# A mixture-of-experts block on one core: search candidates taken off its steps, four experts added back by DMA and four scattered by TensorE

## The edit

1. Search: a step's comparison no longer needs candidates made from the last result. `pre`, the values less each of the 7 digits, is made beside the count, and is compared with the result directly; results are summed up digit by digit.
2. The low parts of gate and up are made by two matmuls a piece (`low_part`, identity times the whole less identity times the high part, 12 pieces of up to 384 columns) and a ScalarE copy, 8 in the search and 4 behind the ranks.
3. Experts 0 to 3 are added by DMA, 4 to 7 scattered. `ST` is no longer turned on TensorE: the slots are transposed once, stored in DRAM, loaded broadcast to 128 partitions (`sr`, 128 x 4096 bf16) and compared with the partition number on VectorE.
4. `y` is weighed in one operation from PSUM, with the bias already multiplied, and the first experts' rows are weighed between the last one-hots; GpSimd issues the first two additions before the last fetch.
5. TensorE's scatter matmuls go part by part, those of the second half partly into the attention's gaps; transposes and scores of the second half come later.

```diff
-CUT = 8
-DE = 5
+LOW = [(0, 3 * c, min(3 * c + 3, 17)) for c in range(6)] + [(1, 3 * c, min(3 * c + 3, 17)) for c in range(6)]
+LOW_AT = 2
+DE = 4
...
+            sp.wait_ge(sr_stored, 16)
+            sp.wait_ge(idx_ready, 6)
+            late = sr_dram.rearrange("o (t e k) -> o t e k", t=T, e=E0)[:, :, DE:E0, :]
+            sp.dma_start(sr[:], late.broadcast_to([P, T, LATE, P])).then_inc(sr_in, 16)
             sp.wait_ge(x_stored, 16)
-            for w, (table, tile, back) in ((1, (s_rows, xb, [s_back] * B)), (0, (x_rows, xs, x_back))):
+            for w, (table, tile) in ((0, (x_rows, xs)), (1, (s_rows, xb))):
                 sp.wait_ge(added[w], 16 * ((DE + 1 - w) // 2))
                 for b in range(B):
                     r = slice(TB * b, TB * b + TB)
-                    sp.dma_start(tile[:, r, :], rows(table)[:, r, :]).then_inc(back[b], 16)
+                    sp.dma_start(tile[:, r, :], rows(table)[:, r, :]).then_inc(x_back[b], 16)
...
-            for e in range(E0):
+            for e in range(7):
                 fetch(e)
-            for e in range(DE):
+            add_rows(0)
+            add_rows(1)
+            fetch(7)
+            for e in range(2, DE):
                 add_rows(e)
...
+            def low_copy(n):
+                j, c0, c1_ = LOW[n]
+                act.wait_ge(low_done, n + 1)
+                a.activation((gate_lo, up_lo)[j][:, P * c0:P * c1_], bank(n % 2, 0, P * (c1_ - c0)), ACT.Copy)\
+                 .then_inc(gate_split, 1)
...
-            def st_copy(e):
-                act.wait_ge(st_done, e - DE + 1)
-                a.activation(ST[:, e - DE].rearrange("p t s -> p (t s)"), bank16(3), ACT.Copy).then_inc(ST_ready, 1)
+            act.wait_ge(sr_done, 1)
+            a.activation(sr16[:], bank(1, 0, P, T * E0), ACT.Copy).then_inc(sr_ready, 1)
+            act.wait_ge(sr_ready, 1)
+            act.dma_start(sr_dram.rearrange("o (r k) -> (o r) k", k=P), sr16[:]).then_inc(sr_stored, 16)
...
+            def low_part(n):
+                j, c0, c1_ = LOW[n]
+                whole, hi = ((gs, gate_hi), (us, up_hi))[j]
+                to, r = bank(n % 2, 0, P * (c1_ - c0)), slice(P * c0, P * c1_)
+                pe.wait_ge(split_hi, j + 1)
+                if n >= 2:
+                    pe.wait_ge(gate_split, n - 1)
+                mm(to, neg_r[:], hi[:, r], start=True, stop=False)
+                mm(to, ident[:], whole[:, r], start=False, stop=True).then_inc(low_done, 1)
...
-                else:
+                elif k < LOW_AT:
                     keep_clock(KEEP["search"], 6)
+                if k >= LOW_AT:
+                    low_part(k - LOW_AT)
...
-            keep_clock(KEEP["ranks"], 3)
+            low_part(8)
+            low_part(9)
+            low_part(10)
+            low_part(11)
...
-            def st_turn(e):
-                pe.wait_ge(pv_sum, 2)
-                if e > DE:
-                    pe.wait_ge(ST_ready, e - DE)
-                for t in range(T):
-                    ins = tr(bank16(3)[:, P * t:P * t + P], S[:, t, e, :], ident16[:])
-                ins.then_inc(st_done, 1)
+            def turn_slots():
+                pe.wait_ge(gate_split, len(LOW))
+                tr(bank(1, 0, P, T * E0), slot[:].rearrange("p t e -> p (t e)"), ident[:]).then_inc(sr_done, 1)
...
             def scatter(b, e):
-                pe.wait_ge(yp_ready, e - DE + 1)
-                for t in range(TB):
-                    for part in range(3):
+                pe.wait_ge(pv_sum, E0)
+                pe.wait_ge(ST_ready, e - DE + 1)
+                for part in range(3):
+                    pe.wait_ge(yp_ready, 3 * (e - DE) + part + 1)
+                    for t in range(TB):
                         ins = mm(bank(3 + b, P * t, P), ST[:, e - DE, TB * b + t, :], yp[:, e - DE, part, :],
                                  start=(e == DE and part == 0 and t == 0), stop=(e == E0 - 1), skip_group_check=True)
                 if e == E0 - 1:
                     ins.then_inc(sc_done, 1)
...
-                if 2 <= e < 2 + E0 - DE:
-                    st_turn(e - 2 + DE)
-                if e == DE + 1:
-                    pe.wait_ge(ST_ready, E0 - DE)
-                    scatter(0, DE)
-            scatter(0, DE + 1)
+                if DE < e < E0 - 1:
+                    scatter(0, e - 1)
+            for e in range(E0 - 2, E0):
+                scatter(0, e)
             scatter(1, DE)
             scatter(1, DE + 1)
-            scatter(0, DE + 2)
-            scatter(1, DE + 2)
...
             turn_x2(0)
-            keep_clock(KEEP["x2"], 6)
+            scatter(1, DE + 2)
             raw_scores(0)
-            turn_x2(1)
-            keep_clock(KEEP["probs"], 6)
-            raw_scores(1)
+            scatter(1, DE + 3)
             keep_clock(KEEP["raw"], 6)
             turn_probs(0)
+            turn_x2(1)
             keep_clock(KEEP["turn"], 6)
             attend_1(0)
+            raw_scores(1)
...
-            def low_weights(n0, n1):
-                for n in range(n0, n1):
-                    j, q = divmod(n, CUT)
-                    whole, hi, lo = ((gs, gate_hi, gate_lo), (us, up_hi, up_lo))[j]
-                    if q == 0:
-                        dve.wait_ge(split_hi, j + 1)
-                    r = slice(CHS * P // CUT * q, CHS * P // CUT * (q + 1))
-                    ins = v.tensor_tensor(lo[:, r], whole[:, r], hi[:, r].bitcast(F32), ALU.subtract)
-                    if q == CUT - 1:
-                        ins.then_inc(gate_split, 1)
             link(v.tensor_scalar(bits[:], pr[:].bitcast(I32), 1, None, ALU.logical_shift_left))
-            link(v.tensor_copy(high[:], halves[:, :, :, 1]))
+            link(v.tensor_scalar(high[:], halves[:, :, :, 1], float(BASE), None, ALU.add))
+            def found(k):
+                return best[:, 2 + k // HALF if k % HALF == 0 else k % 2]
             for k in range(SEARCH):
-                cur, nxt, cnd = best[:, 2 if k == HALF else k % 2], best[:, (k + 1) % 2], cand[:, int(k == HALF)]
+                cur, nxt = found(k), best[:, (k + 1) % 2]
                 if k == HALF:
-                    thr = best[:, k % 2, 0, :].unsqueeze(1).broadcast_to([P, T, E0])
+                    thr = nxt_found.unsqueeze(1).broadcast_to([P, T, E0])
                     link(v.tensor_tensor(above[:], high[:], thr, ALU.subtract))
                     link(v.scalar_tensor_tensor(out=above[:], in0=above[:], scalar=float(ABOVE), in1=low[:], op0=ALU.mult,
                                                 op1=ALU.add))
-                    link(v.tensor_scalar(code[:], above[:], 0.0, 65535.0, ALU.max, ALU.min))
+                    link(v.tensor_scalar(code[:], above[:], float(BASE), 65535.0, ALU.max, ALU.min))
+                half = high if k < HALF else code
+                if k % HALF == 0:
+                    v.tensor_tensor(cmp[:], half[:].unsqueeze(1).broadcast_to([P, NM, T, E0]),
+                                    cand[:, k // HALF].unsqueeze(2).broadcast_to([P, NM, T, E0]), ALU.is_ge)\
+                     .then_inc(cmp_ready, 1)
                 else:
-                    link(v.tensor_tensor(cnd, cur[:, 0, :].unsqueeze(1).broadcast_to([P, NM, E0]),
-                                         digits[:, k % HALF, :].unsqueeze(2).broadcast_to([P, NM, E0]), ALU.add))
-                half = high if k < HALF else code
-                v.tensor_tensor(cmp[:], half[:].unsqueeze(1).broadcast_to([P, NM, T, E0]),
-                                cnd.unsqueeze(2).broadcast_to([P, NM, T, E0]), ALU.is_ge).then_inc(cmp_ready, 1)
+                    v.tensor_tensor(cmp[:], pre[:, k % 2], cur[:, 0, :].unsqueeze(1).unsqueeze(1).broadcast_to([P, NM, T, E0]),
+                                    ALU.is_ge).then_inc(cmp_ready, 1)
                 if k == 0:
-                    dve.wait_ge(l1k_done, 1)
-                    v.tensor_scalar(k1T[:], bank(3, 0, BJ), cl[:, 5:6], None, ALU.add).then_inc(l1k_ready, 1)
-                    v.tensor_scalar(low[:], halves[:, :, :, 0], 0.5, float(FIRST_LO), ALU.mult, ALU.add)
-                if k == 1:
+                    v.tensor_scalar(low[:], halves[:, :, :, 0], 0.5, float(BASE + FIRST_LO), ALU.mult, ALU.add)
+                if k == HALF - 1:
                     dve.wait_ge(l1v_done, 1)
                     v.tensor_tensor(v1[:], bank(4, 0, 2 * P, J).rearrange("p (b d) -> p b d", b=B),
                                     bv_b[0:J].unsqueeze(1).broadcast_to([J, B, P]), ALU.add).then_inc(l1v_ready, 1)
-                if k == 2:
-                    dve.wait_ge(l1m_done, 1)
-                    v.tensor_copy(c1[:], bank(5, 256, BJ))
-                if k == 3:
-                    v.tensor_copy(M1[:], bank(5, 0, BJ)).then_inc(l1m_ready, 1)
-                if k >= 4:
-                    low_weights(k - 4, k - 3)
+                elif k < SEARCH - 1:
+                    link(v.tensor_tensor(pre[:, (k + 1) % 2], half[:].unsqueeze(1).broadcast_to([P, NM, T, E0]),
```

(149 more changed lines are left out.)

59 lines of the change are left out of this document (30 added, 29 removed).

## What the kernel has to compute

```python
def _L0_ffn_ref(x, Ws, bs, W1, b1, W2, b2):      # x is (2, 512, 128), layer-normed
    N, E, k = 1024, 8, 128
    xf = x.reshape(N, D)
    route_prob = jax.nn.softmax(xf @ Ws + bs, axis=-1).T
    route_vals, routes = jax.lax.top_k(route_prob, k)
    xin = xf[routes]
    h = jax.nn.gelu(jnp.einsum('ekd,edf->ekf', xin, W1) + b1[:, None, :])
    out = jnp.einsum('ekf,efd->ekd', h, W2) + b2[:, None, :]
    out = out * route_vals[..., None]
    return jnp.zeros((N, D)).at[routes.reshape(-1)].add(out.reshape(-1, D))

x = x + _L0_xattn_ref(ctx_1024, _layernorm(x), ...)
x = x + _L0_ffn_ref(_layernorm(x), ...)          # F = 512
x = x + _L1_xattn_ref(_layernorm(x), ctx_1024, ...)
x = x + _L1_ffn_ref(_layernorm(x), ...)          # 32 experts of 64, four chosen, and a shared one
```

## Baseline

| what | value |
|---|---|
| median of 3 runs | 235.94 us (235.88 to 236.77) |
| profiled execution, its own time | 236.17 us |
| profiled execution, span of the core | 233.7 us |
| busy: PE / DVE / ACT / POOL | 210.4 / 177.3 / 115.4 / 115.8 us |
| chain that ended last: PE / DVE / DMA / POOL | 55% / 24% / 7% / 5% |

### Its profile

How to read it: one execution, slowest core, us unless ns; L and a number is a source line. 1 busy time by engine, 2 the same in 40 slices (tenths; PEclk the granted TensorE clock), 3 DMA queues, 4 the chain that set the end, 5 groups by cost and what they waited for, 6 DMA issues and landing times.

```text
span 233.7 us, 4177 instructions
## 1 busy us (share of the span) xinstructions
PE 210.4 (90%) x1425; PEld 158.5 (68%) x1425; DVE 177.3 (76%) x551; ACT 115.4 (49%) x230; POOL 115.8 (50%) x135
## 2 busy tenths in 40 slices
PE   7789999999989656889997897889999999999984
PEld 2576688888889322459996655758777777777752
DVE  2699798899862888897865865997999855766674
ACT  2079485465434950006891216569555555444450
POOL 5377759958983000274770241201067767767700
PEclk9999999999999999999999799999999999999999
DMA  4907672000003991011237000000000000001001
GB/s 115 343 25 173 254 289 95 1 4 0 0 0 65 429 359 52 0 36 45 31 29 191 3 0 0 3 1 1 0 0 3 1 0 0 0 12 36 0 0 45
DMA packets 11560, 15.43 MB, mean 66 GB/s; under 512 B 885, under 2 KB 10261, under 8 KB 10901
## 3 DMA queue, kind: packets, MB, share of 16 engines
q1 hardware_dynamic: 10417, 13.81, 18.0%
q0 software_dynamic: 976, 0.85, 2.4%
q10 hardware_dynamic: 148, 0.52, 0.6%
HBM read 12.74 MB, written 2.42 MB: 65 GB/s over the span
## 4 chain that ended last, share of the span: by engine, by line
PE 55%; DVE 24%; DMA 7%; POOL 5%; issue 4%; ACT 3%; DVEq 0%; POOLq 0%; ACTq 0%
PE ps L1294 6%; PE ps L1296 6%; PE ps L1295 6%; PE ps L1349 3%; DMA xs<-in_x_dram 3%; PE ps L1334 3%; PE ps L1346 3%; PE ps L1347 3%; PE ps L1050 3%; PE ps L1165 3%; PE ps L1013 2%; DVE region L1641 2%; DMA x_rows<-region,idx 2%; DVE sm L1511 2%; DVE cmp L1604 2%
## 5 line engine op out<-in xcount | busy, mean ns | idle before, releaser
L641 POOL TENSOR_TENSOR hw_lo<-hw,hw_hi 128x512 fp32r<-128x512 f32 x28 | 35.5, 1293 | 21.8 <-ACT hw_hi L865 21.8
L884 ACT ACTIVATE sg<-ps 128x512 f32<-128x512 f32 x34 | 20.1, 595 | 31.0 <-PE ps L1296 26.4
L1845 DVE TENSOR_TENSOR hw<-region,ps 128x512 f32<-128x512 f32 x32 | 21.1, 686 | 14.7 <-PE ps L1334 13.1
L897 PE MATMUL ps<-ones 128*128 128x512 bf16 x91 | 25.1, 405 | 1.0 <-POOL ones L480 1.0
L1832 DVE TENSOR_TENSOR region<-sg,ps 128x512 f32<-128x512 f32 x34 | 23.1, 681 | 3.0 <-PE ps L1296 2.7
L865 ACT ACTIVATE hw_hi<-hw 128x512 fp32r<-128x512 f32 x32 | 18.9, 623 | 1.9 <-DVE hw L1845 1.8
L1050 PE MATMUL ps<-U,region 128*128 128x128 f32 x160 | 19.2, 275 | 0.2 <-ACT region L725 0.2
L574 POOL TENSOR_TENSOR region<-region,rc 128x1024 f32<-128x1024 f32 x8 | 15.3, 1917 | 8.1 <-DVE rc L1512 8.1
L1050 PEld LDWEIGHTS ps<-U,region 128*128 128x128 f32 x160 | 18.6, 192 | 0.4 <-issue 0.4
L1346 PE MATMUL ps<-hw_hi,dn_lo 128*128 128x512 f32 x34 | 17.2, 506 | 0.0
L725 ACT ACTIVATE region<-ps 128x512 f32<-128x512 f32 x16 | 8.7, 595 | 14.8 <-PE ps L1037 14.8
(11 more groups left out here) (313 smaller groups left out, 551.0 us busy)
## 6 DMA issues: line engine op xcount, KB each, us to landing
w1s<-in_w_dram SPq DMA_DIRECT2D x1, 2048.0 KB, 7.7
w2s<-in_w_dram SPq DMA_DIRECT2D x1, 2048.0 KB, 12.9
dn<-in_down_dram SPq DMA_DIRECT2D x1, 1088.0 KB, 8.8
gs<-in_gate_dram SPq DMA_DIRECT2D x1, 1088.0 KB, 5.0
us<-in_up_dram SPq DMA_DIRECT2D x1, 1088.0 KB, 7.4
wk<-in_w_kv_dram SPq DMA_DIRECT2D x1, 512.0 KB, 4.6
wqT<-in_wq_t_dram SPq DMA_DIRECT2D x1, 512.0 KB, 8.0
xs<-in_x_dram ACTq DMA_DIRECT2D x1, 512.0 KB, 7.3
```

The costliest lines, as they stand in the source:

```text
L641: g.tensor_tensor(hw_lo[:, n % 3, :], hidden(n), hw_hi[:, n % 3, :].bitcast(F32), ALU.subtract)\
L884: a.activation(sg[:, n % 2, :], bank(gate_bank(n)), ACT.Silu).then_inc(sg_ready, 1)
L897: mm(bank(b), ones16[:], ones16[:].unsqueeze(1).broadcast_to([P, 4, P]), start=True, stop=True)
L1845: v.tensor_tensor(hw[:, m % NHW, :], hu[:, n % NHU, :], bank(4 + m % 2), ALU.mult).then_inc(hw_ready, 1)
```

## Timing with the edit

Faster: a run takes 1.1% less time than it did.

| what | before | changed |
|---|---|---|
| median | 235.91 us (235.32 to 236.77, 4 runs) | 232.37 us (231.60 to 233.10, 4 runs) |
| ratio, 95% interval | | 0.9885 (0.9853 to 0.9917) |
| profiled execution, its own time | 236.17 us | 232.95 us |
| its span | 233.7 us | 230.9 us |
| first comparison of the search | 78.13 | 77.65 |

The medians differ by 3.5 us, the ratio gives 1.15% or 2.7 us, the spans of the two traces differ by 2.8 us. From the first gate matmul on both need the same to 0.2 us, so the gain lies ahead of it.

What follows compares the result with a forecast made beforehand. The prediction took one chain through search, experts and DMA additions, with the scatter then setting the end. Sum: 0.7 + 1 + 1.05 + 0.7, less 1, plus some 0.4: about 2.9 us, giving 233.1 us, range 231.0 to 235.2.

Steps and rivals of the forecast that it cites:

- Search: In the search: candidates cost 0.25 us of a step; nine of ten steps make them, so about 2.2 us go.
- four low parts behind the ranks: Behind the ranks: they take 3 to 4 us where nine matmuls of ones took 2.1; first row numbers about 1 us late.
- a longer stretch of one-hots: VectorE's one-hots: summing route values expert by expert and the bias rows lengthen the stretch by some 0.5 us.
- 0.7 us would reach the experts: From search to experts: about 0.7 us of the search's gain is left after the parts given back.
- Experts: TensorE's expert loop: three transposes of one-hots at 0.61 us go, more scatters come in; net about 1 us earlier.
- The step that failed: At the join: the 1.05 us DMA wait goes and one VectorE addition leaves the path; 1.05 + 0.7 in the sum.
- that wait goes: VectorE's wait of 1.05 us for the DMA addition vanishes, the last addition being one expert (2.4 us) earlier.
- one of the two additions of 0.69 us moves off the path: At the join of both halves: one VectorE addition no longer lies on the path, 0.7 us in the sum.
- The scatter then sets the end: Behind the experts: the scatter ends last, but VectorE's four splits and four broad comparisons may hold it about 1 us.
- The forecast 0.4 us from a busier TensorE: Ahead of the attention: TensorE idles less, which gives some 0.4 us.
- The way to slower: The 1 MB slots broadcast collides with fetches and additions, holding PSUM banks, and low parts block counts: 238 us; slower 0.07.

## Afterwards

### Why the prediction was right, and which step failed

The prediction said 233.1 us, in a range of 231.0 to 235.2; 232.37 us was measured, 2.7 us faster than the kernel before by the ratio (0.9885). The way and the size came out, but one step of its sum failed, and another term took its place. That the sum came so near is in part luck.

**The main cause.** One expert's rows fewer go through GpSimd's queue of additions and the DMAs behind it. With the fifth expert added by DMA again, and the tables loaded back in the order of before, the kernel took 1.0037 of the time before (0.9998 to 1.0076); the changed kernel took 0.9891 (0.9858 to 0.9925), on another chip. That is 3.4 us, more than the whole gain of 2.6 to 2.7 us: what the other parts of the change give without this one isn't seen in the time. In the traces 1.3 of the 3.4 us lie ahead of the completed rows and 1.2 behind them, where TensorE fell to half clock (0.50 from 136 to 138 us); the same edit takes an expert's scatter from TensorE, and what part of the clock's fall is due to that isn't separated.

GpSimd issues in order, and each addition holds it for 1.6 us. The last addition is issued 3.9 us earlier than before (116.85 against 120.74). Of these, 2.4 us are the distance from the fourth addition to the fifth in the kernel before (118.30 to 120.74); the other 1.5 us come with earlier row numbers and with two additions issued ahead of the last fetch. TensorE's pace matters little here: expert 3's rows lay ready at 114.18 and were added from 116.85 on. The rows are back only 3.2 us earlier (124.86 against 128.08). In this trace the table `x_rows` held them: its last addition landed 5.5 us earlier, and 2.3 us of that were given back, as four loads of 256 KB stood behind it and not two. The Trainium skill, page "DMA: Bandwidth & Descriptors", section "SWDGE vs HWDGE vs iDMA", says that a DMA that accumulates can be issued by GpSimd only, so by this rule the queue can't be shared out; the trace agrees as far as it goes, all additions being issued there.

**Search: the sum came near, its terms did not.** Forecast was that about 2.2 us would leave the search (the making of candidates, 0.25 us in each of nine steps), that 1 us would be given back by four low parts behind the ranks and 0.5 us by a longer stretch of one-hots, and that 0.7 us would reach the experts. From the probabilities to the end of the search the changed kernel takes 16.62 us, before 17.87: 1.25 us left it. Seven of the ten steps lost 0.11 to 0.19 us, two lost nothing and one grew by 0.17, and 0.25 us went ahead of the first comparison. The low parts took back 0.5 us: the first row number comes 0.71 us earlier behind the probabilities (21.10 against 21.81 us). The stretch from the first row number to the last grew by 0.4 us (11.95 against 11.57), so that 0.3 us were left at the last one.

**Search alone: not seen in the time.** With the search put back in the changed kernel it was 1.6 us slower; with the search and the low parts alone on the kernel before it was 0.4% slower than before (interval 0.02% to 0.8%), not faster. In the traces of both, DMA times of the additions and loads back differed by 0.6 to 1.2 us, as much as the search gives. So 0.7 us holds up to the first row number; what of it reaches the end isn't settled.

**Experts: right in size, but not on the path.** Forecast was that TensorE would be about 1 us earlier without three turnings of one-hots. The last expert's `y` begins 22.57 us behind the first row number, before 23.38: 0.8 us. But the DMA path, not this one, ended last. With the turning put back the kernel took 0.9936 of before against 0.9891, 1.1 us more with overlapping intervals; in that trace VectorE's splits ahead of the scatter ended last.

**The step that failed.** In the kernel before VectorE's last addition waited 1.05 us for the rows that come back by DMA. Of this wait the prediction said: "with the last addition one expert (2.4 us) earlier, that wait goes, and one of the two additions of 0.69 us moves off the path. The scatter then sets the end". In the changed trace VectorE still waits 1.44 us for the rows, and then makes both additions, one more than stood behind the DMA before. So the 1.05 us of the wait and the 0.7 us of the addition, 1.75 us of the sum, did not come, and the second addition cost 0.7 us. Even with all additions by DMA left out both VectorE additions stayed on the path, since VectorE splits the last expert's rows until 124.60 and starts the first addition at 124.62. In their place the whole DMA path moved by 3.2 us, of which 2.5 us were left behind the two additions; the forecast sum had 2.9 us from other terms.

**How far the DMA path leads.** Without any addition by DMA the kernel took 0.9843 of before, 1.1 us less than the changed one. Without the fourth alone no gain was seen, with a wide interval (0.9812 to 0.9970): in its trace the eighth fetch, which the change puts behind the first two additions, landed after 4.2 us, and TensorE waited 1.27 us for it. So the two paths lie close together, and the time of single DMAs has a part in which ends last.

**Clock: no gain against before.** The forecast 0.4 us from a busier TensorE ahead of the attention did not come: from the completed rows to the first gate matmul the changed kernel takes 14.37 us, before 14.45, though in the trace of before TensorE ran at 0.50 of its clock from 132 to 134 us and in the changed one at 1.00 there. Of the chain of waits in this stretch TensorE has 7.5 us before and 2.5 us in the changed kernel, the rest being mostly VectorE's and GpSimd's. The change also took the ones matmuls behind the attention from 14 to 8 and changed those within it; no run separates this.

**The way to slower** was a 1 MB broadcast that collides with fetches and additions, and low parts that block the counts. The collision came, its cost did not: the broadcast took 5.9 us, and two row fetches beside it landed after 5.8 and 4.2 us, against 2.5 us before, but the rows and the broadcast were there within 0.1 us of their use (112.56 and 112.46). In one search step of ten the counts were read 0.36 us late.

### What to carry to other kernels

Where several engines hand work to one queue, price the queue's end, not the share of each expert: count its instructions, 1.6 us for each accumulating DMA here, and the landing and loading back behind the last of them, here 3.3 to 4.8 and 2.75 to 5.0 us. Before a term "the wait goes" enters a sum, lay both paths to the join side by side with their new ends, and see whether the engine that does the join is itself free: here VectorE wasn't, and both additions stayed. And a gain far ahead of a join by DMA can be hidden by the spread of the DMAs: 0.7 us against 0.6 to 1.2 us here.

### What the runs showed of the hardware

- The same DMA takes very different times from run to run. The last addition into `x_rows` (128 rows of 512 bytes) landed 3.3 to 4.8 us after its issue began, the loads back took 2.75 us and 3.90 us for the same two copies of 256 KB, and the eighth fetch 2.5 to 4.2 us. The Trainium skill, page "DMA: Bandwidth & Descriptors", section "Anatomy of one DMA — SWDGE (gpsimd) path", has a fit of about 2.0 us and bytes over 436e3; for the 64 KB of a fetch or an addition that gives 2.15 us as an estimate. All fetches and additions in these traces lie above it, the additions at 3.2 us and more.
- Row fetches beside a large load are slow: in every trace with the 1 MB broadcast in which they can be read, the fetch issued 0.2 us behind it landed after 5.4 to 6.0 us and the next after 3.8 to 4.3 us. The same two took 2.5 us each in the kernel before.
- Filler matmuls that stand in order ahead of real work cost more when the clock is down: seven matmuls of ones took 3.11 us at a granted clock of 0.50 to 0.84 (0.50 is 1.2 GHz) and 1.67 us at 1.00 (2.4 GHz), and the fetch behind them came 1.55 us later. What TensorE did before the fall doesn't set the two runs apart: the same instructions, 0.45 us later by the trace's time, and both idled between the row numbers. The cause of the fall isn't shown. The two levels are those of the Trainium skill, page "TensorE: Matmul & The Clock Gate", Part 1.
- The counts of a search step are read 0.49 us after TensorE began them when VectorE has made the differences (448 elements, 0.39 us) meanwhile, and 0.42 us when it hasn't. That VectorE is busy isn't the reason: it waits 0.24 us for the counts after the differences, and in a step with another operation of 0.41 us in their place the read came after 0.42 us too. Only the differences are followed by a wait for their own completion; that this costs the 0.07 us isn't shown.
